# Layers 1 and 2 of a recommendation tower regrouped: three of five tiles contracted in fp32, low parts of the other two on GpSimd, VectorE only multiplies

### What is the reference?

```python
x0 = xk = inputs                                 # (b, 39, 16)
for idx, (W, b) in enumerate(params):            # W: (39, 39 or 64, 128)
    z = einsum('bhd,bkd,hks->bsd', x0, xk, W) + b[None, :, None]
    z = relu(z)
    if idx != 2:
        xk = z[:, :64, :]                        # goes to the next layer
        direct.append(z[:, 64:, :])
    else:
        direct.append(z)
logit = sum(concatenate(direct, axis=1), axis=-1)
h = concatenate([logit, dense_ctx], axis=1)
h = maximum(h @ W_top1 + b_top1, 0); h = maximum(h @ W_top2 + b_top2, 0); y = h @ W_top3
```

### Which lines change?

The program is laid out anew, without loops (all steps are written out). A column has 11 steps in place of 20: layer 0 in chunks of 3, 2 and 2 tiles, all contracted in fp32; then layer 2 of the column before and layer 1 of this one, each in four chunks of five tiles, of which three are contracted in fp32 and two are split. The tiles of layers 1 and 2 pair two fields with all 64 hidden rows, so the hidden half is replicated only twice, and ScalarE writes both copies straight from one PSUM bank into another; x is replicated 64 times by DMA. The rings are 3 (products), 3 (high) and 2 (low) chunks deep. Half of the x tiles (`xs`) have one buffer, the other half (`xa`) two. GpSimd adds whole 512-wide columns and sums over the dimensions once in four.

```diff
-CHUNKS = [(0, 0, 2, 1), (0, 2, 2, 1), (0, 4, 2, 1), (0, 6, 1, 1)]
+CHUNKS = [(0, 0, 3, 0), (0, 3, 2, 0), (0, 5, 2, 0)]
+CHUNKS += [(2, 5 * c, 3, 2) for c in range(4)]
+CHUNKS += [(1, 5 * c, 3, 2) for c in range(4)]
+RING_S, RING_H, RING_L = 3, 3, 2
...
+            def load_x(g, c):
+                before = g - 1 if c > 1 else g - 2
+                if before >= 0:
+                    t = (before + 1) * STEPS + FIRST[2] + c
+                    sp.wait_ge(mult_s, chunks(t))
...
+                for a in range(2):
+                    n = 4 if c == 3 and a == 1 else 5
+                    of = bass.AP(tensor=rows.tensor, offset=rows[10 * c + a:10 * c + a + 1].offset,
+                                 ap=[[0, HALF], [2 * D * 128, n], [1, C]])
+                    sp.dma_start(to[a * HALF:(a + 1) * HALF, 0:n], of).then_inc(ready, 16)
...
+            def low_part(t):                       # GpSimd
+                _, _, _, np_ = CHUNKS[t % STEPS]
+                pool.wait_ge(high_p, p_chunks(t))
+                if chunks(t) > RING_L:
+                    pool.wait_ge(contracted, chunks(t) - RING_L)
...
+                for i in range(np_):
+                    ins = nc.gpsimd.tensor_tensor(low[:, k % RING_L, i], prod[:, k % RING_S, nf + i],
+                                                  high[:, k % RING_H, i].bitcast(FP32), ALU.subtract)
+                ins.then_inc(low_p, 1)
...
+            def read_hidden(layer, g):             # ScalarE
...
+                for a in range(2):
+                    ins = nc.scalar.activation(y[k][a * HALF:(a + 1) * HALF], bank[rows], ACT.Relu,
+                                               bias=bias[rows, layer:layer + 1])
+                ins.then_inc(hidden[k], 1)
...
+            def high_parts(t):                     # ScalarE
...
+                if np_ and k >= RING_H:
+                    act.wait_ge(contracted, k + 1 - RING_H)
+                if np_:
+                    act.wait_ge(mult_s, chunks(t))
+                    nc.scalar.activation(high[:, k % RING_H, 0:np_], prod[:, k % RING_S, nf:nf + np_],
+                                         ACT.Copy).then_inc(high_p, 1)
...
+            def multiply(t):                       # VectorE
...
+                if k >= RING_S:
+                    dve.wait_ge(contracted, k + 1 - RING_S)
+                a, b = operands(t, 0, nf + np_)
+                nc.vector.tensor_tensor(prod[:, k % RING_S, 0:nf + np_], a, b, ALU.mult).then_inc(mult_s, 1)
...
+            def contract(t):                       # TensorE
...
+                if begin and order >= 2:
+                    pe.wait_ge(layer_read, order - 1)
+                pe.wait_ge(mult_s, k + 1)
+                for i in range(nf):
+                    ins = nc.tensor.matmul(bank, wf[layer][:, FULL[layer].index(first + i)], prod[:, k % RING_S, i],
+                                           start=begin and i == 0, stop=end and i == nf - 1 and np_ == 0)
...
+                    for i in range(np_):
+                        nc.tensor.matmul(bank, wh[layer][:, at + i], high[:, k % RING_H, i], start=False, stop=False)
+                        nc.tensor.matmul(bank, wl[layer][:, at + i], high[:, k % RING_H, i], start=False, stop=False)
+                    if np_:
+                        pe.wait_ge(low_p, p_chunks(t))
+                    for i in range(np_):
+                        ins = nc.tensor.matmul(bank, wh[layer][:, at + i], low[:, k % RING_L, i],
+                                               start=False, stop=end and i == np_ - 1)
                 ins.then_inc(contracted, 1)
```

More of the change, by code:

```diff
@@ L42 @@
 C = DQ * 128
[L43 to L60, removed]
-CHUNKS = [(0, 0, 2, 1), (0, 2, 2, 1), (0, 4, 2, 1), (0, 6, 1, 1)]
[L62 to L80, removed]
+T12 = 20
+T0 = 7
+CHUNKS = [(0, 0, 3, 0), (0, 3, 2, 0), (0, 5, 2, 0)]
+CHUNKS += [(2, 5 * c, 3, 2) for c in range(4)]
+CHUNKS += [(1, 5 * c, 3, 2) for c in range(4)]
+STEPS = len(CHUNKS)
+FIRST = {0: 0, 2: 3, 1: 7}
+LAST = {0: 2, 2: 6, 1: 10}
+MAX_S, MAX_P = 5, 2
+RING_S, RING_H, RING_L = 3, 3, 2
+HIDDEN_AT = {0: LAST[0] + 3, 1: LAST[1] + 2, 2: None}
+DIRECT_AT = {0: LAST[0] + 4, 1: LAST[1] + 2, 2: LAST[2] + 3}
+XR0_AT = LAST[0] + 2
+ADD_AT = {"01": LAST[1] + 4, "2": LAST[2] + 4}
+X_ROWS = F0 + 3 * T0
 X_BLOCKS = -(-F0 * D // 128)
@@ L83 @@
 X_WRITES = 4
[L86 to L98, removed]
-def has_chunk(t):
[L103 to L109, removed]
@@ L112, in replica @@
[L112 to L135, removed]
@@ L138, in column_of @@
[L138 to L167, removed]
-    return None
@@ L171, in sides @@
[L171 to L193, removed]
@@ L196, in wait @@
[L196 to L202, removed]
+X_AT = (-2 * STEPS + 7, -2 * STEPS + 9)
+TOP_AT = (5 * STEPS + 2, 5 * STEPS + 5, 5 * STEPS + 8, 6 * STEPS + 1, 6 * STEPS + 4)
+SIDE_LAG = 2
+END = SLOTS * STEPS + 3 * STEPS
+SPLIT = {n: [first + nf + i for layer, first, nf, np_ in sorted(CHUNKS) if layer == n for i in range(np_)]
+         for n in range(3)}
@@ new lines, with column, counted @@
+FULL = {n: [first + i for layer, first, nf, np_ in sorted(CHUNKS) if layer == n for i in range(nf)]
+        for n in range(3)}
+def has_chunk(t):
+    late = CHUNKS[t % STEPS][0] == 2
+    return 0 <= t and late <= t // STEPS < SLOTS + late
+def column(t):
+    return t // STEPS - (CHUNKS[t % STEPS][0] == 2)
+def counted(events):
+    out, n = [], 0
+    for t in range(END):
+        n += bool(events(t))
+        out.append(n)
+    return lambda t: out[min(t, END - 1)] if t >= 0 else 0
+chunks = counted(has_chunk)
@@ new lines, with layer_at, instance @@
+p_chunks = counted(lambda t: has_chunk(t) and CHUNKS[t % STEPS][3])
+def layer_at(t, steps):
+    for layer, at in steps.items():
+        if at is None:
+            continue
+        begin = t - at
+        if begin % STEPS == 0 and has_chunk(begin + FIRST[layer]):
+            return layer, column(begin + FIRST[layer])
+    return None
+directs = counted(lambda t: layer_at(t, DIRECT_AT))
+def instance(layer, g):
+    t = (g + (layer == 2)) * STEPS + LAST[layer]
+    return sum(has_chunk(s) for s in range(t + 1) if s % STEPS in LAST.values()) - 1
@@ new lines, with side_count, lookup_steps @@
+SIDES = sorted([(4 * STEPS * n + at, "x", n, i) for n in range(BT) for i, at in enumerate(X_AT) if n > 0]
+               + [(4 * STEPS * n + at, "top", n, i) for n in range(BT) for i, at in enumerate(TOP_AT)])
+SIDE_OF = {s[0]: (place + 3, *s[1:]) for place, s in enumerate(SIDES)}
+assert len(SIDE_OF) == len(SIDES)
+def side_count(kind, n, i):
+    if kind == "x" and n == 0:
+        return i + 1
+    return next(place for place, *rest in SIDE_OF.values() if rest == [kind, n, i])
+def lookup_steps(n):
+    begin, end = 4 * STEPS * n + X_AT[1] - 4 * STEPS + 5, 4 * STEPS * n + X_AT[0] - 3
+    begin = max(begin, 2)
+    return [begin + f * (end - begin) // F0 for f in range(F0)]
@@ L203, in build @@
+LOOKUPS = {}
+for _n in range(1, BT):
+    for _f, _t in enumerate(lookup_steps(_n)):
+        LOOKUPS.setdefault(_t, []).append((_n, _f))
+def build(nc, ids, tables, dense_t, w0a, w0b, w1, w2, biases, wt1, wt1d, wt2, wt3, bt1, bt2,
           ident_dram, out):
@@ L264, in build @@
[L264 to L271, removed]
+        flat = xa[:, 1].rearrange("p t c -> p (t c)")
+        stage = {n: flat[:, (n - 1) * T12 * S:n * T12 * S].rearrange("p (t s) -> p t s", s=S) for n in (1, 2)}
@@ L272, in build @@
+        flat0 = prod[:, 0].rearrange("p t c -> p (t c)"), prod[:, 1].rearrange("p t c -> p (t c)")
+        stage0 = [f[:, 0:T0 * S].rearrange("p (t s) -> p t s", s=S) for f in flat0]
+        scratch = nc.dram_tensor("scratch", (BT, X_ROWS * D, 128), FP32, kind="Internal").ap()
         ids_in = sem("ids_in")
         gathered = sem("gathered")
+        ident_in = sem("ident_in")
+        w0_in = sem("w0_in")
+        weights_in = sem("weights_in")
+        pads = sem("pads")
+        high_weights = sem("high_weights")
@@ L281, in build @@
-        rounded = sem("rounded")
-        low_dve = sem("low_dve")
-        low_pool = sem("low_pool")
-        contracted = sem("contracted")
+        mult_s = sem("mult_s")
+        high_p = sem("high_p")
+        low_p = sem("low_p")
+        contracted = sem("contracted")
+        hidden = {n: sem(f"hidden{n}") for n in (1, 2)}
+        layer_read = sem("layer_read")
+        added = {n: sem(f"added{n}") for n in ("01", "2")}
+        halved = sem("halved")
+        logits_ready = {n: sem(f"logits_ready{n}") for n in ("01", "2")}
@@ L345, in x_replicas_12 @@
-            def x_replicas_12(it, q):
-                for hg in range(HG):
-                    rows = scratch_x[8 * hg:8 * hg + 8, (q + 1) * C:(q + 2) * C].unsqueeze(0).to_broadcast([16, 8, C])
-                    sp.dma_start(x_rep[:, (q + 1) % 4, hg], rows).then_inc(rep_in, 16)
-            def columns_before(it, q, behind):
-                n = it * 4 + (q - behind)
-                return None if isinstance(it, int) and not 0 <= n < SLOTS else n
```

(276 more changed lines are left out.)

410 lines of the change are left out of this document (112 added, 298 removed).

### What did one profiled run look like?

The page is one execution under the profiler, slowest core; times in us unless marked ns, Lnnn a source line. Parts: engine busy times, 40 slices in busy tenths (PEclk is TensorE's granted clock), DMA queues, the critical chain, the costliest instruction groups (busy, mean ns, idle before and its releaser), DMA issues.

```text
span 3060.3 us, 35227 instructions
## 1 busy us (share of the span) xinstructions
PE 2601.9 (85%) x8656; PEld 1544.4 (50%) x8656; DVE 2778.8 (91%) x1955; ACT 1446.5 (47%) x2158; POOL 2492.1 (81%) x2116
## 2 busy tenths in 40 slices
PE   0688888889888888888888888898888888888998
PEld 0355555545455455554545555454554555545565
DVE  2589989899898989989899898998989999898996
ACT  1344445445454445444454454454544454544554
POOL 5888888788888878888788887887878888886775
PEclk9799999999999999999999999999999999999999
DMA  4746365454565455464553654545645555644541
GB/s 122 170 115 146 85 147 133 109 136 109 132 136 123 115 129 128 114 152 113 118 139 92 147 135 110 133 101 130 147 109 120 126 127 125 139 114 130 147 105 31
DMA packets 239650, 377.93 MB, mean 123 GB/s; under 512 B 36529, under 2 KB 64194, under 8 KB 239298
## 3 DMA queue, kind: packets, MB, share of 16 engines
q1 hardware_dynamic: 219554, 371.88, 46.7%
q0 software_dynamic: 19968, 5.15, 5.1%
q10 hardware_dynamic: 32, 0.01, 0.0%
HBM read 352.25 MB, written 24.65 MB: 123 GB/s over the span
## 4 chain that ended last, share of the span: by engine, by line
POOL 44%; issue 27%; DVE 19%; PE 4%; DMA 3%; SPq 1%; ACT 1%; DVEq 1%; POOLq 1%; ACTq 0%
POOL prod_l L469 22%; DVE prod L640 16%; POOL emb L458 16%; POOL half_sum L482 3%; DVE prod_l L652 3%; DMA xk_rep<-scratch_k 2%; POOL dim_sum L488 2%; PE z L736 1%; PE z L754 1%; POOL acc L491 1%; PE z L746 1%; PE z L747 1%; ACT prod_h L598 1%; SPq L343 0%; DMA scratch_k<-r 0%
## 5 line engine op out<-in xcount | busy, mean ns | idle before, releaser
L469 POOL TENSOR_TENSOR prod_l<-prod,prod_h 128x512 fp32r<-128x512 f32 x960 | 1388.1, 1457 | 388.3 <-ACT prod_h L598 382.4
L598 ACT ACTIVATE prod_h<-prod 128x512 fp32r<-128x512 f32 (+1 forms) x1280 | 1051.5, 822 | 1351.1 <-DVE prod L640 1321.9
L640 DVE TENSOR_TENSOR prod<-x_rep,rep 128x1536 f32<-128x1536 f32 (+1 forms) x1024 | 1477.9, 1477 | 30.3 <-PE z L754 24.8
L652 DVE TENSOR_TENSOR prod_l<-prod,prod_h 128x512 fp32r<-128x512 f32 (+1 forms) x640 | 915.4, 1430 | 127.1 <-ACT prod_h L598 127.0
L458 POOL DMA_INDIRECT emb<-in_tbl,ids_sb x624 | 750.9, 1203 | 133.8 <-issue 109.5
L746 PE MATMUL z<-prod_h,w2h 128*128 128x512 f32 x832 | 515.0, 619 | 74.5 <-ACT prod_h L598 74.5
L736 PE MATMUL z<-prod,w1f 128*128 128x512 f32 x1024 | 524.3, 593 | 2.4 <-DVE prod L640 2.4
L640 DVE TENSOR_TENSOR prod<-x_rep,x_rot 128x1024 f32<-128x1024 f32 (+1 forms) x256 | 440.7, 1777 | 87.0 <-DMA x_rot<-scratch 58.1
L746 PE MATMUL z<-prod_h,w1h 128*128 128x512 f32 x768 | 491.9, 641 | 0.0
L736 PE MATMUL z<-prod,w2f 128*128 128x512 f32 x896 | 466.2, 602 | 3.2 <-DVE prod L640 3.2
L754 PE MATMUL z<-prod_l,w2h 128*128 128x512 f32 x832 | 305.4, 430 | 117.9 <-DVE prod_l L652 98.7
(11 more groups left out here) (43 smaller groups left out, 1742.6 us busy)
## 6 DMA issues: line engine op xcount, KB each, us to landing
xk_rep<-scratch_k SPq DMA_DIRECT2D x512, 256.0 KB, 7.4
x_rot<-scratch SPq DMA_DIRECT2D x448, 234.0 KB
x_rep<-scratch SPq DMA_DIRECT2D x320, 256.0 KB, 7.5
scratch_k<-r SPq DMA_DIRECT2D x128, 128.0 KB, 2.3
x_rep<-scratch SPq DMA_DIRECT2D x64, 234.0 KB
emb<-in_tbl,ids_sb POOLq DMA_INDIRECT x624
scratch<-x_t SPq DMA_DIRECT2D x16, 256.0 KB, 2.4
prod<-in_w SPq DMA_DIRECT2D x2, 1280.0 KB, 9.3
```

The costliest lines, as they stand in the source:

```text
L469: nc.gpsimd.tensor_tensor(prod_l[:, j % RING, n], prod[:, j % RING, n], prod_h[:, j % RING, n].bitcast(FP32), ALU.subtract).then_inc(low_p ...
L598: nc.scalar.activation(prod_h[:, j % RING, 0:ns], prod[:, j % RING, 0:ns], ACT.Copy).then_inc(rounded, 1)
L640: nc.vector.tensor_tensor(dst, a, b, ALU.mult).then_inc(multiplied, 1)
L652: nc.vector.tensor_tensor(prod_l[:, j % RING, 0:n], prod[:, j % RING, 0:n], prod_h[:, j % RING, 0:n].bitcast(FP32), ALU.subtract).then_inc ...
```

### What were the times without the change?

| what | value |
|---|---|
| median of three executions | 3060.78 us |
| profiled execution: span | 3060.3 us |
| granted TensorE clock, mean | 0.972 |
| VectorE busy | 2778.8 us, 91% |
| TensorE busy | 2601.9 us, 85% |
| GpSimd busy | 2492.1 us, 81% |
| ScalarE busy | 1446.5 us, 47% |
| DMA, main queue: bytes and share of 16 engines' span | 371.88 MB, 46.7% |
| chain that ended last, by engine | POOL 44%, issue 27%, DVE 19%, PE 4%, DMA 3% |

### What did the forecast say?

VectorE was taken to bound the kernel before; after it, TensorE (40 to 41 us) and GpSimd (36) plus 1.5 us waiting give 42.5 per column: 64 x 42.5 = 2720, plus 60 and 16, called 2795 us; 2670 to 2980 in 8 of 10.

### Faster or slower?

The kernel now needs 5.8% more time.

The changed kernel takes 3237.03 us (median of four, 3236.09 to 3243.07) against 3059.53 us before (median of four, 3060.78 for the first three): ratio 1.0578, 95% interval 1.056 to 1.0596. It is 5.8% slower.

What follows compares the result with a forecast made beforehand.

Steps and rivals of the forecast that it cites:

- The engines' sum: Whole column: TensorE 40 to 41 us and GpSimd 36, coupled through short rings, plus mutual waiting, give 42.5 us.
- little lost between them: TensorE and GpSimd, two nearly full engines coupled through short rings: 1.5 us of mutual waiting added per column.
- the forecast's start and end: Outside the 64 columns: 60 us of start and 16 us for layer 2 of the last column.
- 2.95 forecast: VectorE's multiplications for a chunk of five tiles: 2.95 us, from 1477 ns for 1280 elements on average.
- GpSimd's term: GpSimd per column: subtractions 20.7 us, lookups about 12.5, sums some 2.6, together 36 us.
- no longer the limit: VectorE after the change: subtractions gone, multiplications left cost 27.7 us per column, so it no longer bounds the kernel.
- That it bound the old kernel: VectorE bounds the kernel before: busy 2778.8 of 3060 us, 915.4 of them subtractions.
- the verdict on the transfers: Replicating x 64 times, 7.1 MB per column, takes 27 us of all 16 DMA engines; nothing added to 42.5 us.
- this very way: Strongest rival: `xs`, one buffer refilled behind the next column's loads, comes late; column 49.5 us, kernel 3245; slower 0.10.
- all that is slower: Any outcome slower than the kernel before: chance 0.10, against faster 0.87 and same 0.03.
- The 7 us of lateness: In the rival case the refill of `xs` between layer 2 and layer 1 comes 7 us late in each column.
- The clock: TensorE's granted clock stays as granted so far, making about 39.5 us per column 40 to 41.

### Why was the prediction wrong?

- **The main cause of the measured outcome** is that half of the tiles with replicated x (`xs`) have one buffer, and their refill is queued behind 2.6 MB for the next column. VectorE waits 884 us for it. With the refill merely issued first, the kernel took 2806 us, 431 less; with nobody waiting for it, 2755, 482 less. Against 3060 before, the engines' gain of 305 us was real, and the wait took it and 177 us more.
- **The engines' sum held.** It said 42.5 us a column: TensorE 40 to 41, GpSimd 36, little lost between them. With nobody waiting for the refill a column took 41.9 us ((2755 - 76) / 64, the 76 being the forecast's start and end), and TensorE was busy for 40.3 us of it (2576.2 / 64). A chunk of five tiles took VectorE 2.82 us (2.95 forecast), a subtraction 1.28 us (1.29). GpSimd's term was too high, 31.9 us busy (2044.7 / 64), as a lookup took 0.95 us and not 1.2. VectorE, 26.5 us busy in the changed kernel, was no longer the limit, as said. That it bound the old kernel was not tested, and the chain of that kernel ran 44% through GpSimd and 19% through VectorE.
- **The step that failed** is the verdict on the transfers, whose cost the sum put at nothing: "27 us of all 16 DMA engines" a column was taken from the old kernel's average (371.88 MB in 46.7% of its span, 260 GB/s), set beside a column of 42.5 us, and left out. The wait for the refill cost 7.5 us a column instead (482 / 64). The changed kernel moves 462.91 MB in 68.8%, 208 GB/s by the same reckoning or 34.8 us a column, and 185 GB/s in the windows in which the DMA engines are full. A refill in a hurry meets the full queue, not the average: from the first issue of the loads ahead of it to the last read that waits for it a column took 35 us (median), 145 GB/s for its 5.1 MB. The old kernel's own full windows (66 of 550), at 217 GB/s, would have given 33 us a column.
- **The order was seen and not followed through.** The prediction named this very way, one buffer refilled behind the next column's loads, with 3245 us, and gave all that is slower 10%. The 7 us of lateness in it were assumed and not worked out, so that 3245 lies so near 3237 is luck. VectorE waited 13.8 us a column, of which the ring and a VectorE with time to spare absorbed about half. The step to write out was this, with the numbers of one column of the changed kernel: the loads ahead are issued at 1549.4; VectorE has read the old contents at 1557.6; the new ones are wanted four chunks later, at TensorE's 3.96 us a chunk near 1573.4, 24 us after the first issue. Until the last read 5.65 MB were moved, 5.1 MB of them the loads and the refill. By an estimate from these numbers that takes 22 us at the average of 260 GB/s, in time, and 30 us at the 185 GB/s of a full queue, too late; in the trace it was 37 us, 13 too late.
- **The clock** was taken as that of before (0.972); it was 0.934. In 63 of 550 windows of 4 us it lay below 0.75, with nobody waiting in 6. TensorE's busy time for the same matmuls was 2718 us against 2576 with nobody waiting: 142 of the 482 us came this way. The rest is idle time: its waits for VectorE's products grew by 251 us (291.5 against 40.6) and those for ScalarE before the transposes of x, held up behind the same late product, by 87 us (87.7 against 0.8). The Trainium skill, TensorE: Matmul & The Clock Gate, section "What's actually happening", names the two levels, 1.2 and 2.4 GHz; the granted 0.50 and 1.00 agree.
- **Where the rate went:** with each replica read from another place the full queue moved 208 GB/s instead of 185 and the kernel took 2993 us. Part of the lateness thus comes from reading one row 64 times. Filling all 128 partitions in one transfer gained nothing (3252 us, and 3214 with half-width transfers of one tile). Why a full queue moves no more than this stays open, and a second buffer for `xs` was not tried.

### What carries over to other kernels?

For a buffer that is refilled within a pass, write down when it comes free, when it is wanted, and all bytes that the queue holds in front of it, at the rate that the trace shows while the DMA engines are full. An average share, 47% before and 69% after, says nothing of that wait. Issue what is wanted first before what is double-buffered: here that alone turned a kernel 5.8% slower into one 8.5% faster (2806 against 3065 us beside it).

### What did the runs show of the hardware?

- A 256 KB transfer whose source pattern began with a count of 2 held its queue for 5.2 us and made the kernel 7855 us long; with the same bytes and the counts exchanged (64 outside) it was 1.4 us and 3252 us.
- Reading 2 KB rows 64 times over cost about a tenth of the rate of full DMA engines (185 against 208 GB/s in the windows with share 0.95 or more; 189 in two other runs with 64 reads of a row).
- GpSimd's operations became shorter once VectorE took one operand of each product from PSUM and subtracted no more: lookups 953 ns after 1203, subtractions 1278 ns on average after 1457. That this is why was not tried by itself.
